# The opening of a fused attention and expert kernel: LayerNorm factors on another queue, separate scale chains, and wkv split by order of use

**Trace summary.** The page is one execution under the profiler, slowest core; times in us unless marked ns, Lnnn a source line. Parts: engine busy times, 40 slices in busy tenths (PEclk is TensorE's granted clock), DMA queues, the critical chain, the costliest instruction groups (busy, mean ns, idle before and its releaser), DMA issues. The chain is left out here.

```text
span 1794.6 us, 42217 instructions
## 1 busy us (share of the span) xinstructions
PE 1650.9 (92%) x14906; PEld 1152.5 (64%) x14906; DVE 1240.0 (69%) x2971; ACT 1227.1 (68%) x2797; POOL 1285.7 (72%) x1444
## 2 busy tenths in 40 slices
PE   1999999999999999999999999999962789999997
PEld 0556666666666666666666666666641678888886
DVE  4777777777777777777777787777645665555553
ACT  2587888878777887877888878777753554444443
POOL 4478888788878888888888888887774244545543
PEclk9999999999999999999999999999975899999999
DMA  4277776677667767777766767656677663445441
GB/s 141 49 139 137 149 148 133 150 146 147 140 135 149 141 140 152 145 140 135 145 140 135 150 131 143 134 113 113 148 138 212 165 106 67 74 75 74 73 75 28
DMA packets 635352, 226.79 MB, mean 126 GB/s; under 512 B 574994, under 2 KB 625984, under 8 KB 634764
## 3 DMA queue, kind: packets, MB, share of 16 engines
q1 hardware_dynamic: 619612, 207.43, 56.4%
q0 software_dynamic: 15536, 16.67, 5.9%
HBM read 67.72 MB, written 16.83 MB: 47 GB/s over the span
## 5 line engine op out<-in xcount | busy, mean ns | idle before, releaser
L556 POOL TENSOR_TENSOR p_parts<-p_space,p_parts 112x487 f16<-112x487 f32 x512 | 559.6, 1116 | 115.2 <-ACT p_parts L700 114.4
L691 ACT ACTIVATE p_space<-scores_ps,shift 112x487 f32<-112x487 f32 x508 | 336.1, 666 | 7.5 <-POOL p_parts L556 6.0
L923 DVE TENSOR_SCALAR_CACHE_REDUCE passed<-scores_ps 112x487 f16<-112x487 f32 x502 | 302.8, 663 | 25.8 <-PE scores_ps L1187 25.3
L753 ACT ACTIVATE k_hi<-proj_ps 128x488 fp32r<-128x488 f32 x250 | 144.7, 579 | 214.9 <-PE proj_ps L1160 214.9
L700 ACT ACTIVATE p_parts<-p_space 112x487 f16<-112x487 f32 x512 | 276.8, 609 | 0.0
L998 DVE SCALAR_TENSOR_TENSOR v_sb<-proj_ps,v_sb 128x512 f16<-128x512 f32 x251 | 173.5, 691 | 138.0 <-ACT v_sb L767 125.9
L803 ACT ACTIVATE o_space<-scores_ps,b_sb,undo 128x256 f32<-128x256 f32 x280 | 140.2, 563 | 184.8 <-PE scores_ps L1317 182.0
L666 POOL DMA_INDIRECT out_dram<-pt_space,ot_space x70 | 113.2, 1617 | 189.2 <-ACT pt_space L813 166.1
L992 DVE TENSOR_TENSOR k_lo<-proj_ps,k_hi 128x488 fp32r<-128x488 f32 x250 | 166.5, 666 | 84.3 <-ACT k_hi L753 82.3
L1218 PE MATMUL pv_ps<-v_sb,pt_space 128*128 128x128 f16 x2048 | 218.0, 221 | 6.7 <-DVE o_space L1040 4.2
L1317 PE MATMUL scores_ps<-o_parts_space,arena 128*128 128x256 f16 x1680 | 196.1, 279 | 20.0 <-DMA o_parts_space<-pt_space 10.3
(11 more groups left out here) (260 smaller groups left out, 3556.6 us busy)
## 6 DMA issues: line engine op xcount, KB each, us to landing
w_part<-in_L_ffn_w_dram SPq DMA_DIRECT2D x64, 256.0 KB
arena<-in_L_ffn_w_dram SPq DMA_DIRECT2D x28, 512.0 KB, 5.6
ctx_sb<-in_ctx_dram SPq DMA_DIRECT2D x32, 375.0 KB
pt_space<-p_parts SPq DMA_TRANSPOSE x256
x_sb<-in_x_dram SPq DMA_DIRECT2D x32, 112.0 KB
res_sb<-in_x_dram SPq DMA_DIRECT2D x32, 112.0 KB
out_dram<-x_sb SPq DMA_DIRECT2D x32, 112.0 KB
xn_dram<-xn SPq DMA_DIRECT2D x32, 112.0 KB
```

Source lines behind the costliest of these rows:

```text
L556: pool.tensor_tensor(p_parts[0:LQ, p % PS, h, 1, 0:LK], p_f[0:LQ, p % 2, h, 0:LK], p_parts[0:LQ, p % PS, h, 0, 0:LK], ALU.subtract).then_i ...
L691: act.activation(p_f[0:LQ, p % 2, h, 0:LK], score_bank(p, h)[0:LQ, 0:LK], ACT.Exp, bias=shift[0:LQ, p // 2 % 2, n:n + 1], scale=-1.0, accu ...
L753: act.activation(k_hi[:, j], ps[:, 0:LKP], ACT.Copy).then_inc(kq_high, 1)
L923: dve.tensor_scalar(passed_of(p, h), score_bank(p, h)[0:LQ, 0:LK], P_SHIFT, None, ALU.add, ALU.min, accum_out=shift[0:LQ, p // 2 % 2, n:n ...
```

**Timings so far.**

| what | before |
|---|---|
| time, median of 3 runs | 1792.67 us (1790.69 to 1795.54) |
| the profiled execution, its time / its span | 1796.46 us / 1794.6 us |
| mean granted TensorE clock | 0.973 |
| TensorE / VectorE / ScalarE / GpSimd busy share of the span | 92% / 69% / 68% / 72% |
| VectorE's maxima over wkv, wq, wout | 4.41, 2.28, 2.28 us |
| both halves of wkv asked for on SyncE's queue | 1.74 to 2.80 us |
| end of the last maximum to the start of the high parts (the scale chain) | 25.13 to 28.47 us |
| first transpose of batch 0 to its kv_f, all four VectorE evacuations | 26.89 us; 31.83 to 33.65 us |
| ScalarE's high parts of wq, wout | 1.99 us each, at 34.20 and 36.09 us |
| TensorE busy, 26 to 42 us / 47 to 60 us / 200 to 1200 us | 2.40 of 16 / 13.00 of 13 / 986.32 of 1000 us |

**Reference program.**

```python
def attention(x, latents, ln_m_g, ln_m_b, ln_l_g, ln_l_b, Wq, Wkv, Wout):   # 16 heads of 64
    x = layer_norm(x, ln_m_g, ln_m_b)             # the context
    lat = layer_norm(latents, ln_l_g, ln_l_b)
    q = lat @ Wq
    kv = jnp.concatenate([x, lat], axis=1) @ Wkv  # 256 x 2048
    k, v = jnp.split(kv, 2, axis=-1)
    ...
    attn = softmax(q k^T * 64 ** -0.5)
    return (attn @ v) @ Wout                      # 1024 x 256
x = x + tanh(g_xattn[0]) * attention(ctx_1024, _layernorm(x), ...)
x = x + tanh(g_ffn[0]) * experts(_layernorm(x), gate_w, w1, b1, w2, b2)   # top 2 of 8
```

**Patch.** The LayerNorm factors, the two gates and gate_w are loaded from ScalarE's queue instead of SyncE's, the factors as 8 contiguous rows that TensorE transposes. SyncE asks for wq directly behind wkv, then batch 1, then wout. One chain that found all scales becomes three: the input's, wkv's, and that of wq and wout. For wq and wout VectorE's maximum of |w| is replaced by a sum of |w| over each partition, which ScalarE accumulates in an activation (an upper bound of the maximum; the power of two can be smaller). The four pieces of wkv are K heads 0 to 7, V heads 0 to 7, K heads 8 to 15, V heads 8 to 15, split in this order, each over both halves of the contraction; TensorE waits for each where it uses it first. kv_lo of batch 0 is made by VectorE instead of GpSimd. The statistics of batch 1 are taken at step -10 instead of -16, the clearing of the first v_sb stands at step -6 instead of -9, and the high parts of wq and wout at steps -6 and -3 instead of -10.

```diff
+        ln_rows = carve(o_space, 0, [128], F32)[0:4 * KD, :]
+        unused = o_parts_space[:, :].bitcast(F16)[:, 0:KD * INNER]
...
+        KV_PIECES = (0, INNER, 512, INNER + 512)
+        def kv_piece(holder, n):
+            return holder[:, :, KV_PIECES[n]:KV_PIECES[n] + 512]
...
             load(0)
             for k in range(KD):
-                sp.dma_start(stage[:, k], wkv[k * 128:(k + 1) * 128]).then_inc(w_loaded, 16)
-            for n, a in enumerate((ln_m_g, ln_m_b, ln_l_g, ln_l_b)):
-                sp.dma_start(affine[:, n, :], a.rearrange("(k p) -> p k", p=128), allow_slow_non_contiguous=True).then_inc(small_loaded, 16)
-            sp.dma_start(tanh_g[:, 0:1], g_x.partition_broadcast(128)).then_inc(small_loaded, 16)
-            sp.dma_start(tanh_g[:, 1:2], g_f.partition_broadcast(128)).then_inc(small_loaded, 16)
-            sp.dma_start(gate_sb[:, :, :], gate_w.rearrange("(k p) e -> p k e", p=128)).then_inc(small_loaded, 16)
+                sp.dma_start(stage[:, k], wkv[k * 128:(k + 1) * 128]).then_inc(w_loaded[k], 16)
             sp.dma_start(stage_q, wq.rearrange("(k p) n -> p k n", p=128)).then_inc(wq_loaded, 16)
+            load(1)
             sp.dma_start(stage_out, wout.rearrange("(j p) n -> p j n", p=128)).then_inc(wout_loaded, 16)
-            load(1)
...
-                if j in (4, 6) and is_batch(nb):
+                if j in (4, 6) and is_batch(nb) and nb >= 1:
...
-                if t == -NP - 1:
-                    pool.wait_ge(w_ready, 2)
+                if t == -NP + 2:
+                    pool.wait_ge(norm_done, 2)
+                    pool.wait_ge(w_ready, 4)
                     pool.wait_ge(kvlo_done, 2)
                     pool.memset(v_sb[0][96:128, KT - 1], 0.0).then_inc(v_cleared, 1)
                     pool.wait_ge(v_cleared, 1)
                 if t == -1:
-                    pool.wait_ge(w_ready, 4)
+                    pool.wait_ge(w_ready, 6)
...
-            act.wait_ge(small_loaded, 16 * 7)
-            act.activation(tanh_g[:, :], tanh_g[:, :], ACT.Tanh).then_inc(tanh_done, 1)
+            for n, a in enumerate((ln_m_g, ln_m_b, ln_l_g, ln_l_b)):
+                act.dma_start(ln_rows[KD * n:KD * (n + 1), :], a.rearrange("(k p) -> k p", p=128)).then_inc(small_loaded, 16)
+            act.dma_start(tanh_g[:, 0:1], g_x.partition_broadcast(128)).then_inc(tanh_loaded, 16)
+            act.dma_start(tanh_g[:, 1:2], g_f.partition_broadcast(128)).then_inc(tanh_loaded, 16)
+            act.dma_start(gate_sb[:, :, :], gate_w.rearrange("(k p) e -> p k e", p=128)).then_inc(gate_loaded, 16)
+            act.wait_ge(wq_loaded, 16)
+            act.activation(unused.rearrange("p (k n) -> p k n", k=KD), stage_q, ACT.Abs, accum_out=peak[:, 1:2]).then_inc(sums_known, 1)
+            def kv_high(n):
+                act.activation(kv_piece(wkv_hi, n), kv_piece(stage, n), ACT.Copy, scale=scale[:, 0:1]).then_inc(w_high, 1)
             act.wait_ge(scales_ready, 1)
-            for k in range(KD):
-                act.activation(wkv_hi[:, k], stage[:, k], ACT.Copy, scale=scale[:, 0:1]).then_inc(w_high, 1)
+            kv_high(0)
+            kv_high(1)
...
                 if t == -NP - 2:
+                    kv_high(2)
+                    kv_high(3)
+                if t == -NP + 2:
+                    act.wait_ge(scales_ready, 2)
                     act.activation(wq_hi[:, :, :], stage_q, ACT.Copy, scale=scale[:, 1:2]).then_inc(w_high, 1)
+                if t == -3:
...
-                    if b in (-1, 0) and j == 0:
+                    if (b, j) in ((-1, 3), (0, 0)):
...
+                if t == -NP:
+                    act.wait_ge(wout_loaded, 16)
+                    act.wait_ge(sums_known, 1)
+                    act.activation(unused.rearrange("p (j n) -> p j n", j=NP), stage_out, ACT.Abs, accum_out=peak[:, 2:3]).then_inc(sums_known, 1)
+                    act.wait_ge(tanh_loaded, 32)
+                    act.activation(tanh_g[:, :], tanh_g[:, :], ACT.Tanh).then_inc(tanh_done, 1)
...
-            def weight_scales():
-                flat = lambda a: a.rearrange("p k n -> p (k n)")
-                dve.wait_ge(small_loaded, 16 * 7)
+            def largest(turn, first, last):
+                n = last - first
+                dve.wait_ge(peaks_moved, 4 * turn + 2)
+                then(dve.tensor_reduce(peak_t[0:n, 0:1], tail_bank[0:n, 0:128], AX.X, ALU.max))
+                then(dve.tensor_scalar(peak_diag[0:n, first:last], ident[0:n, 0:n], peak_t[0:n, 0:1], None, ALU.mult))
+                dve.sem_inc(peaks_moved, 1)
+            def broadcast(turn, first, last):
+                dve.wait_ge(peaks_moved, 4 * turn + 4)
+                then(dve.tensor_copy(peak_e[:, first:last], tail_bank[:, 128:128 + last - first]))
+            def input_peaks():
+                dve.wait_ge(ln_turned, 1)
+                then(dve.tensor_copy(affine[:, :, :].rearrange("p a k -> p (a k)"), tail_bank[:, 136:136 + 4 * KD]))
                 dve.tensor_reduce(peak[:, 3:4], affine[:, 0:4:2, :], AX.XY, ALU.max, apply_absolute_value=True)
-                dve.tensor_reduce(peak[:, 4:5], affine[:, 1:4:2, :], AX.XY, ALU.max, apply_absolute_value=True)
-                dve.wait_ge(w_loaded, 32)
-                dve.tensor_reduce(peak[:, 0:1], flat(stage), AX.X, ALU.max, apply_absolute_value=True)
-                dve.wait_ge(wq_loaded, 16)
-                dve.tensor_reduce(peak[:, 1:2], flat(stage_q), AX.X, ALU.max, apply_absolute_value=True)
-                dve.wait_ge(wout_loaded, 16)
-                then(dve.tensor_reduce(peak[:, 2:3], flat(stage_out), AX.X, ALU.max, apply_absolute_value=True))
+                then(dve.tensor_reduce(peak[:, 4:5], affine[:, 1:4:2, :], AX.XY, ALU.max, apply_absolute_value=True))
                 dve.sem_inc(peaks_moved, 1)
-                dve.wait_ge(peaks_moved, 2)
-                then(dve.tensor_reduce(peak_t[0:5, 0:1], tail_bank[0:5, 0:128], AX.X, ALU.max))
-                then(dve.tensor_scalar(peak_diag[0:5, 0:5], ident[0:5, 0:5], peak_t[0:5, 0:1], None, ALU.mult))
+            def input_scale():
+                largest(0, 3, 5)
+                broadcast(0, 3, 5)
+                then(dve.scalar_tensor_tensor(out=peak_e[:, 3:4], in0=peak_e[:, 3:4], scalar=16.0, in1=peak_e[:, 4:5], op0=ALU.mult, op1=ALU.add))
+                powers(3, 4, 156.0)
+                then(dve.tensor_scalar(affine[:, :, :].rearrange("p a k -> p (a k)"), affine[:, :, :].rearrange("p a k -> p (a k)"), scale[:, 3:4], None, ALU.mult))
+            def kv_scale():
+                for k in range(KD):
+                    dve.wait_ge(w_loaded[k], 16)
+                    last = dve.tensor_reduce(undo[:, 4 + k:5 + k], stage[:, k], AX.X, ALU.max, apply_absolute_value=True)
+                then(last)
+                then(dve.tensor_tensor(peak[:, 0:1], undo[:, 4:5], undo[:, 5:6], ALU.max))
                 dve.sem_inc(peaks_moved, 1)
-                dve.wait_ge(peaks_moved, 4)
-                then(dve.tensor_copy(peak_e[:, 0:5], tail_bank[:, 128:133]))
-                then(dve.scalar_tensor_tensor(out=peak_e[:, 3:4], in0=peak_e[:, 3:4], scalar=16.0, in1=peak_e[:, 4:5], op0=ALU.mult, op1=ALU.add))
-                powers(0, 4, 156.0)
+                largest(1, 0, 1)
+                broadcast(1, 0, 1)
+                powers(0, 1, 156.0)
                 dve.sem_inc(scales_ready, 1)
-                then(dve.tensor_scalar(affine[:, :, :].rearrange("p a k -> p (a k)"), affine[:, :, :].rearrange("p a k -> p (a k)"), scale[:, 3:4], None, ALU.mult))
+            def other_scales():
+                broadcast(2, 1, 3)
+                powers(1, 3, 156.0)
                 then(dve.tensor_tensor(undo[:, 2:3], inverse[:, 3:4], inverse[:, 0:1], ALU.mult))
...
-                then(dve.tensor_scalar(undo[:, 3:4], undo[:, 2:3], inverse[:, 2:3], 1.0 / V_SCALE, ALU.mult, ALU.mult))
+                dve.tensor_scalar(undo[:, 3:4], undo[:, 2:3], inverse[:, 2:3], 1.0 / V_SCALE, ALU.mult, ALU.mult)
                 then(dve.tensor_scalar(undo[:, 4:5], undo[:, 2:3], inverse[:, 3:4], -float(DH) ** -0.5, ALU.mult, ALU.mult))
                 then(dve.tensor_scalar(undo[:, 0:1], undo[:, 4:5], inverse[:, 1:2], None, ALU.mult))
+                dve.sem_inc(scales_ready, 1)
                 dve.wait_ge(tanh_done, 1)
                 then(dve.tensor_scalar(undo[:, 1:2], undo[:, 3:4], tanh_g[:, 0:1], None, ALU.mult))
-                dve.sem_inc(scales_ready, 1)
...
-            def split_kv_weights():
+            def kv_low(n):
+                dve.wait_ge(w_high, n + 1)
+                dve.scalar_tensor_tensor(out=kv_piece(wkv_lo, n), in0=kv_piece(stage, n), scalar=scale[:, 0:1], in1=kv_piece(wkv_hi, n), op0=ALU.mult, op1=ALU.subtract).then_inc(w_ready, 1)
+            def first_input_low():
                 for k in range(KD):
-                    dve.wait_ge(w_high, k + 1)
```

(77 more changed lines are left out.)

**Predicted.** The prediction took the opening to be bound by TensorE waiting on other engines before its first projection matmul. 15.3 us gained less 2.5 given back took 12.8 off 1792.7: 1780 us, range 1774 to 1787.

**After the run.** About level: a run takes 0.3% less time than it did.

| | before | after |
|---|---|---|
| time, median | 1791.24 us (1786.66 to 1795.54, 6 runs) | 1786.56 us (1783.51 to 1787.62, 6 runs) |
| ratio after / before | | 0.997, 95% interval 0.9959 to 0.9982 |
| the profiled execution, its time / its span | 1796.46 / 1794.6 us | 1786.37 / 1784.5 us |
| mean granted TensorE clock | 0.973 | 0.971 |
| first projection matmul | 42.26 us | 27.19 us |

The kernel is faster by about 5 us. The first projection matmul comes 15.07 us earlier, but 9.31 us of that is gone again at the first scores. What is left there, 5.76 us, agrees with the time: 0.18% to 0.41% of 1791 us is 3.2 to 7.3 us.

What follows compares the result with a forecast made beforehand.

Steps and rivals of the forecast that it cites:

- The first matmul near 27 us, 15 us earlier: Opening, up to TensorE's first projection matmul: earlier scale and quartered low parts start it near 27 us instead of 42.26.
- TensorE is busy once it has started, so the gain is carried to the end: From the first projection matmul on: TensorE is busy nearly throughout, so an earlier start should move everything behind it.
- 2 to 3 us given back before the first scores: First projection matmul to first scores: waits for wkv quarters, sums and scales between evacuations, turned sums cost 2 to 3 us.
- The way to the other side that was named: ScalarE's sums delay evacuations, TensorE stalls 15 us and more, batch 1's normalization is late: near 1796 us; slower given 0.02.

**Why the prediction was right in direction and too large.**

**The first matmul near 27 us, 15 us earlier.** Right: the wkv maximum started at 15.23 us (14 forecast), the scale was there at 22.88 us (22 forecast), and 27.19 us was measured for the first projection matmul, against 42.26 us before. The reasons are those given, of unequal weight. That the maximum no longer waits behind the small loads brought 1.10 us (it started at 16.33 before). That two of the three maxima left the path brought 4.49 us up to ScalarE's high parts (7.65 us after the maximum's start instead of 12.14). The largest part, 9.48 us, lies behind the scale (4.31 us from the high parts to the first matmul instead of 13.79): the input's evacuation, which stood behind 3.3 us of other VectorE work (28.53 to 31.83 us), is taken up at once, a quarter of wkv instead of the whole must be split first, and kv_lo on VectorE took 1.24 us where GpSimd's stood beside VectorE's work for 5.53 us.

**TensorE is busy once it has started, so the gain is carried to the end.** Wrong from the first projection matmul to the first scores, right behind them. From the first scores to the end of the span the profiled executions of before, after and the five variants took 1719 to 1725 us (before 1794.6 - 69.7 = 1724.9, after 1784.5 - 63.9 = 1720.6); with one exception below, the next scores followed the first by 7.3 us in each.

**2 to 3 us given back before the first scores.** This term of the sum, 2.5 us taken off 15.3 gained, failed: it measured 9.3 us (27.44 us from first projection matmul to first scores before, 36.75 us after). That TensorE would wait for the turned sums was foreseen, but its price was guessed and not added up along VectorE's queue. **The main cause of the small outcome is the third scale chain, that of wq and wout, which now runs in the middle of the projections.** TensorE, which turns and spreads the chain's values, stood still for 6.2 us ahead of its third K unit, and for the next two units its granted clock was 0.50 instead of 1.00, which cost 2.4 us more; 0.55 us went in a longer slow start. In a kernel where no chain is left there (the scale of wq found with that of wkv, wout given wq's scale) the first scores came at 55.57 us instead of 63.94, 8.4 us earlier. 0.9 us of that was an earlier first projection matmul; from there to the first scores it took 29.3 us, so 7.5 of the 9.3 us were back. The time was 1781.08 us, 0.9943 of before (0.9926 to 0.996), where the change alone gave 0.997 (0.9959 to 0.9982). Two things stay open: 1.8 us of the 9.3, of which 0.8 is a longer wait at the first scores and 0.4 one at the first Q unit; and why this kernel's time gained 10.9 us (at most 13.3 by its interval) where its first scores gained 14.1.

**What makes the chain late is not its place in TensorE's order; by the timeline it is its place in VectorE's queue.** With TensorE's two instructions of the chain, turn and spread, moved one and two steps later, TensorE waited 6.63 us at the first Q unit instead, for the low parts of wq, and the first scores came at 64.29 us. Ahead of the chain's reduction VectorE had the statistics of batch 2 (1.47 us), low parts of K and V (0.64 and 0.67 us) and a quarter of wkv (1.27 us), back to back from 34.89 to 38.6 us. No run moved the chain within VectorE's queue, so how much this alone costs is not shown. An estimate: the chain's last input, ScalarE's sum over wout, was there at 34.89 us; in wkv's chain, where VectorE had nothing else in hand, the spread started 1.15 us after the last input (19.90 to 21.05 us), and the third K unit starts 0.51 us after the spread; that gives 36.55 us instead of 41.19, and some 1.6 us of stop would be left even then. One step of the chain itself took 1.70 us instead of 0.22: with GpSimd's 1.80 us clearing moved behind the chain it took 0.22 us. The Trainium skill, "SBUF — State Buffer", section "Who interferes with whom", says that the two engines share a pair of ports, that a tensor_scalar of VectorE can enter a mode that uses them, and that whoever comes second is then blocked for the whole instruction; the trace agrees, as the product began 0.12 us after the clearing and ended 0.02 us after it (38.87 + 1.70 = 40.57, 38.75 + 1.80 = 40.55). With the clearing moved the first scores came 2.3 us earlier, 1.5 of it by this step, and 5.1 us of the stop stayed.

**The clock.** The prediction had no term for it. With 20 matmuls of no use put into the gap the granted clock stayed at 1.00 and the third K unit's matmuls took 0.38 us instead of 0.59 to 0.61, so the halving follows from TensorE's standing still. The first scores came at 61.05 us in that kernel, 2.89 us earlier. The Trainium skill, "TensorE: Matmul & The Clock Gate", section "What's actually happening", calls the throttled clock the default that activity releases; the runs agree, with 0.50 after a stop and 1.00 where the same gap was filled.

**VectorE was not simply overbooked.** With the chain gone it was still busy 11.98 of the 14 us from 27 to 41 us, and TensorE waited 0.4 us at the first Q unit and 2.4 us at the first scores. But the slack is thin: with a chain for wout alone, its turn one step and its other steps three steps later than in the changed kernel, the first Q unit still started at 40.44 us, yet ScalarE stood 4.28 us for wout's scale and TensorE 4.75 us for q_lo. The first scores came at 59.65 us, 4.3 us earlier than with the change alone, but behind that stop the granted clock was 0.50 from 60 to 64 us and the next scores followed after 9.93 us instead of 7.32. Of the 4.3 us only 1.7 were left, and the time was 1786.11 us, as with the change alone (1786.56 us).

**The range.** 1786.56 us lies just inside 1774 to 1787 us, but the forecast change of 12.7 us was 4.7 by the medians. That the time lies inside is luck: the forecast started from 1792.67 us, the median of three runs, and 4.7 us less than that is 1788.0, outside; the six runs have 1791.24. An error of 7 us in one term, about the range's half-width, was not allowed for. The way to the other side that was named, ScalarE's sum over wout and the q weights holding evacuations so long that TensorE stalls, did not bind: the 1.90 us sum held the second K unit's high part back by 1.0 us, from 33.86 to 34.89 us, but VectorE took up its low part only at 36.21 us, after its own work, and TensorE did not wait for either.

**What to carry to other kernels.**

When a chain of small dependent steps across engines is moved off the front of a kernel into its running part, add up for each of its steps what stands ahead in that engine's queue; here a 0.27 us reduction started 3.7 us after the chain's last input was there, behind bulk work of the same engine. Moving the waiting instruction on the engine that starves only moves the stop; look for the consumer that needs the value last (here the low parts of wq) and find the value earlier, in a chain that already exists, if its inputs are there (the sum over wq was: 18.4 us, before wkv's maximum at 19.7). Price a stop of TensorE with the clock behind it: here 6.2 us of stop cost 8.6. And follow a gain past the next stop before counting it: in the kernel with a chain for wout alone, 4.3 us at the first scores were 1.7 at the next.

**What the hardware showed that was not expected.**

- A product of VectorE on 2 partitions took 1.70 us beside a GpSimd memset of 1.80 us, and 0.22 us without it.
- TensorE's first 7 to 13 projection matmuls ran at half speed (0.59 to 0.64 us each, against 0.37 to 0.38 later) in every kernel, while the rows show a granted clock of 1.00 there; behind the stop the same durations stood beside 0.50. How long the slow start lasted differed between kernels with the same instructions there: the 24th matmul started 6.17 to 7.59 us after the first. For that reason first scores are comparable between kernels to about 1.5 us only.
